# Moving the LayerNorm square from ScalarE to VectorE in an adaptive-LayerNorm transformer block

## What was changed

The square of a tile is computed by VectorE as x times x, where ScalarE's Square activation did it. VectorE's instruction stands at the same place of the emitted program and waits for the same events as the cast (the tile's load and the last reading of `xbf` and `xsq`). The statistics matmuls wait for both marks.

```diff
-        em.op("scalar", lambda s: s.activation(xbfb[:, :], x_src_ap, AF.Copy),
-              waits=w_cast, inc=True)
-        s_c2 = em.op("scalar", lambda s: s.activation(xsqb[:, :], x_src_ap, AF.Square),
-                     inc=True)
-        state["cast_mark"] = s_c2
+        s_c1 = em.op("scalar", lambda s: s.activation(xbfb[:, :], x_src_ap, AF.Copy),
+                     waits=w_cast, inc=True)
+
+        def _sq(v):
+            with nc.allow_low_precision(reason="bf16 x^2 operand for LN variance stats"):
+                return v.tensor_tensor(xsqb[:, :], x_src_ap, x_src_ap, ALU.mult)
+        v_sq = em.op("vector", _sq, waits=list(w_cast), inc=True)
+        em.drain("vector")
+        state["cast_mark"] = s_c1
+        state["sq_mark"] = v_sq
 
     def emit_ln_piece(x_src_ap, dst_fn, cvec, svec_col, prow_s, prow_q, state, rows_b, pbc, t1b, xbfb, xsqb, fill_fn=None, fill_fn2=None, precast_fn=None):
-        w_mm = [state["cast_mark"], misc["CG"]]
+        w_mm = [state["cast_mark"], state["sq_mark"], misc["CG"]]
```

## What the kernel has to compute

```python
mod = (_silu(L0_c) @ L0_wmod).reshape(L0_c.shape[0], 6, 1, -1)
sa, ca, ga, sb, cb, gb = (mod[:, 0], mod[:, 1], mod[:, 2], mod[:, 3], mod[:, 4], mod[:, 5])
ga = (2 * (ga >= 0) - 1) * jnp.maximum(jnp.abs(ga), 0.25)
gb = (2 * (gb >= 0) - 1) * jnp.maximum(jnp.abs(gb), 0.25)
h = _layernorm(x, axis=-1) * (1 + ca) + sa
x = x + ga * _L0_attn_ref(h, L0_attn_W_Q, L0_attn_W_K, L0_attn_W_V, L0_attn_W_O)
h = _layernorm(x, axis=-1) * (1 + cb) + sb
x = x + gb * _L0_ffn_ref(h, L0_ffn_gate_w, L0_ffn_w_gate, L0_ffn_w_up, L0_ffn_w_down, L0_ffn_sh_gate, L0_ffn_sh_up, L0_ffn_sh_down, L0_ffn_se_gate_w)
```

## The kernel as it stood

| | |
|---|---|
| lowest measured time before | 4172.33 us |
| profiled execution: its own time, its span | 4170.14 us, 4168.6 us |
| PE / DVE / ACT / POOL busy, share of the span | 81% / 27% / 15% / 11% |
| LN1: first and last square on ScalarE start | 148.4 us and 503.1 us |
| LN2: first and last square on ScalarE start | 2244.7 us and 2356.2 us |
| an `xl` load, 1024 KB, from issue to landing (median) | 10.4 us |
| DMA busy in the first five slices of 104.2 us, tenths | 9 8 6 5 5 |

### Profiler output for the unedited kernel

The page is one execution under the profiler, slowest core; times in us unless marked ns, Lnnn a source line. Parts: engine busy times, 40 slices in busy tenths (PEclk is TensorE's granted clock), DMA queues, the critical chain, the costliest instruction groups (busy, mean ns, idle before and its releaser), DMA issues. The chain is left out here.

```text
span 4168.6 us, 46287 instructions; the slowest of 8 cores (4150.7 to 4168.6 us)
## 1 busy us (share of the span) xinstructions
PE 3366.9 (81%) x14394; PEld 1368.2 (33%) x14394; DVE 1119.4 (27%) x2039; ACT 640.0 (15%) x1312; POOL 469.3 (11%) x891
## 2 busy tenths in 40 slices
PE   3433378888888888888886269999999999999997
PEld 0222222222222222222233124444444444444443
DVE  0244422222222222222223522122231222212212
ACT  0223222222222222222212210000000000000000
POOL 1100000000000000000000003122121221211211
PEclk8666677777777777777787589999999999999999
DMA  9865511010111101010122026454554544554544
GB/s 209 139 134 125 121 31 16 16 16 16 16 16 20 21 16 16 16 21 16 16 38 39 0 41 88 73 73 75 77 77 71 75 75 74 76 84 64 79 74 117
DMA packets 128926, 246.51 MB, mean 59 GB/s; under 512 B 15681, under 2 KB 56770, under 8 KB 126402
## 3 DMA queue, kind: packets, MB, share of 16 engines
q0 software_dynamic: 125824, 209.92, 32.6%
q1 hardware_dynamic: 2882, 33.63, 2.2%
HBM read 444.94 MB, written 8.39 MB: 109 GB/s over the span
## 5 line engine op out<-in xcount | busy, mean ns | idle before, releaser
L588 PE MATMUL pacc<-h_full,rA 128*128 128x512 bf16 x2560 | 599.8, 395 | 14.5 <-DMA rA<-wk 14.4
L1293 PE MATMUL pdn<-ysb,rD 128*128 128x512 bf16 x2560 | 567.6, 385 | 15.3 <-DVE ysb L1237 15.3
L1183 PE MATMUL px<-h,rA 128*128 128x512 bf16 x2560 | 568.1, 380 | 0.8 <-ACT comb L347 0.8
L1208 PE MATMUL px<-h,rA 128*128 128x512 bf16 x2560 | 565.6, 379 | 0.0
L588 PEld LDWEIGHTS pacc<-h_full,rA 128*128 128x128 bf16 x2560 | 256.1, 101 | 343.6 <-issue 70.4
L1293 PEld LDWEIGHTS pdn<-ysb,rD 128*128 128x128 bf16 x2560 | 253.1, 99 | 328.3 <-issue 36.4
L1225 DVE TENSOR_TENSOR ysb<-x1s,px 128x1024 bf16<-128x1024 bf16 x80 | 97.7, 1221 | 960.6 <-PE px L1208 960.6
L1183 PEld LDWEIGHTS px<-h,rA 128*128 128x128 bf16 x2560 | 251.0, 98 | 305.0 <-issue 4.7
L1208 PEld LDWEIGHTS px<-h,rA 128*128 128x128 bf16 x2560 | 250.5, 98 | 302.1
L1303 DVE SCALAR_TENSOR_TENSOR x_own<-pdn,gbcl,x_own 128x512 f32<-128x512 f32 x320 | 240.2, 751 | 338.8 <-PE pdn L1293 338.8
L1197 ACT ACTIVATE x1s<-px 128x1024 bf16<-128x1024 f32 x80 | 81.9, 1024 | 1480.8 <-PE px L1183 1480.8
(11 more groups left out here) (153 smaller groups left out, 2431.8 us busy)
## 6 DMA issues: line engine op xcount, KB each, us to landing
rB<-wmodA POOLq DMA_DIRECT2D x96, 512.0 KB, 10.2
rA<-wg POOLq DMA_DIRECT2D x128, 256.0 KB, 4.8
rA<-wu POOLq DMA_DIRECT2D x128, 256.0 KB, 4.7
rD<-wd POOLq DMA_DIRECT2D x256, 128.0 KB, 5.9
xl<-ximg SPq DMA_DIRECT2D x16, 1024.0 KB, 10.4
rA<-wk POOLq DMA_DIRECT2D x32, 256.0 KB, 4.6
rA<-wq POOLq DMA_DIRECT2D x32, 256.0 KB, 4.8
rA<-wv POOLq DMA_DIRECT2D x32, 256.0 KB, 4.6
```

Source lines behind the costliest of these rows:

```text
L588: t.matmul(pacc[:, bank * 512:bank * 512 + 512], ub[:, (dc % 8) * 128:(dc % 8) * 128 + 128], moving_fn(dc, qtr), start=(dc == 0), stop=(dc ...
L1183: lambda t, ub=ub, dc=dc, half=half: t.matmul(px1[:, half * 512:half * 512 + 512], ub[:, (dc % 8) * 128:(dc % 8) * 128 + 128], h2[:, dc * ...
L1208: lambda t, ub=ub, dc=dc, half=half: t.matmul(px3[:, half * 512:half * 512 + 512], ub[:, (dc % 8) * 128:(dc % 8) * 128 + 128], h2[:, dc * ...
L1293: t.matmul(pdn[rot][:, :], ub[:, dloc * 128:dloc * 128 + 128], ysb[:, hc * 1024 + th * 512: hc * 1024 + th * 512 + 512], start=(hc == 0), ...
```

## A guess before measuring

It took loops through ScalarE and VectorE to bound the LayerNorm stages, with the tile's load also on the first stage's loop. Savings of 14 + 29 = 43 us off 4172 us gave a forecast of 4130 us, range 4115 to 4160.

## On the chip

New time over old: 0.9889, so faster.

The changed kernel takes 4129.72 us at the lowest, where the kernel before had 4172.33; the median of all its 11 runs is 4140.92. The ratio to the time before is 0.9889, 95% interval 0.9864 to 0.9915: 1.1% faster. Runs in which the cores of a die were disturbed (up to 4500 us) are left out of every comparison here.

A forecast was written before the change was run, and what follows sets the result against it.

The forecast's parts named there:

- a slot of 1.80 us: Second LayerNorm stage: with the square off ScalarE's queue ahead of the broadcast-row copy, VectorE's multiply comes 1.80 us earlier per tile.
- The sum: Both LayerNorm stages: 14 + 29 = 43 us off 4172 us, about 1%.
- The price on VectorE: Moved square: 2292 ns estimated from a same-shape tensor_tensor; 2.3 us in idle time against 2.4 for cast and copy.
- The danger named: Square and cast reading one tile: slower if the square exceeds 4.6 us; at 8 us, 4256 us; chance of slower 0.02.
- Second stage, 14 us forecast: Second LayerNorm stage, loop through ScalarE and VectorE: 1.80 us earlier per tile, eight casts, about 14 us.
- First stage, 29 us forecast: First LayerNorm stage, loop through load, ScalarE and VectorE: some 1.8 us per tile, 16 tiles, about 29 us.
- the loads would let the gain through: First stage: DMA shared with modulation weights, busy half to two thirds, passes the gain; if loads set the pace, 4158 us.

## Review

### Why the prediction was right

**Where the gain came from.** The change gained 1.1% because it took the square, a slot of 1.80 us, out of ScalarE's queue ahead of the copy of the broadcast rows, for which VectorE's multiply, the next step of every tile, was waiting. The prediction said so, and the traces show it at its size: a tile of the second LayerNorm stage went from 16.65 to 14.85 us. That it is the place in the queue, and not the other engine, is shown by leaving the square on ScalarE but behind that copy: a tile of the second stage then takes 14.86 us. (That kernel's 0.982 of the time before, against 0.989, has a second cause: in the first stage its tile loads landed in 8.1 us instead of 9.9.)

The Trainium skill, "PSUM — Partial Sum Buffer", section "Engine vs sequencer instructions", says that the queues of ScalarE and VectorE are strictly first in, first out. The trace agrees: before the change the broadcast matmul was done at 2288.68 us (2288.10 + 0.58), and the copy of it started at 2291.36, when ScalarE had gone through the cast and the square.

```profile
2288.10 0.58 PE L344 MATMUL pdn<-rowbf,ones_row_bf 1*128 1x512 bf16 x1 [9.37 <-ACT rowbf L416]
```

**The sum.** The prediction added 14 us for the second stage and 29 us for the first, 43 in all; the stages gave 13.2 and 27.1, 40.3 in all. That the lowest time, 4129.72 us, is the forecast 4130 almost to the digit is chance: the runs compared spread over 15 us.

**The price on VectorE.** The prediction took 2.3 us from the multiply of the same shape; the square measured 2292 ns. It expected the square to end just ahead of the copy, 2.3 us against 2.4; in the traces VectorE is still idle for 0.64 us (first stage) and 0.80 us (second) between the square and the multiply. In the second stage the square starts 0.62 us before the cast; in the first, a copy of the modulation product stands between the cast and the awaited copy. With the square done twice on VectorE a tile of the second stage took 16.67 us and the whole gain was gone (ratio 1.0018), so the moved work is free only up to that slack.

The Trainium skill, "VectorE: DVE Perf Modes", section "The TRN2 errata — SBUF-src ops pay a fixed extra latency per instruction", gives (N+151)/0.96 ns for an f32 tensor_tensor add, 2291 ns at N = 2048. An estimate by that gives the square the same price; the trace agrees, with 2292 ns for a multiply that writes bf16.

**The danger named, that cast and square hold each other up when they read one tile together,** did not show: in the first stage the cast took a mean of 1909 ns before the change and 1909 ns beside the square, and the square 2292 ns, as long as the multiply.

**Second stage, 14 us forecast, 13.2 measured.** The step that is off is the count of eight squares at 1.80 us each. A copy has the next tile's square ahead of it, and the last tile's copy has none, so only seven slots were to be had. The first square, now beside the first cast instead of behind it, gained about 0.6 us more. From the first cast to the first multiply the time fell from 15.80 to 13.37 us, a slot and those 0.6 us; with the square left on ScalarE behind the copy it fell to 14.01, the slot alone. Six more slots of 1.80 us add 10.8, and together that is 13.2.

**First stage, 29 us forecast, 27.1 measured.** The loop ran as told (last piece on VectorE, load of the freed buffer, cast, copies, multiply), and taking the square off it shortened a tile by 1.69 us on average (23.23 to 21.54), a little under 1.80. The forecast counted sixteen slots, but here too the last tile's copy had no square ahead of it; fifteen slots of 1.80 us are 27.0. That the loads would let the gain through was right: they landed as late as before (9.9 us both times), so earlier loads are not where the gain came from. With the change in the second stage alone a tile of the first kept 23.39 us.

**What the prediction's reason missed.** It trusted the loads because the DMA engines were busy half to two thirds of the stage. The share says nothing on the one load that is on the loop: its landing turned on which load went out first. With the modulation weight loads held until the tile's load was issued, and nothing else moved, the landing fell from 9.9 to 6.0 us, a tile from 21.54 to 17.70 us, and the kernel took 4076.5 us where the kernel before took 4176.4 on the same chip (two runs). And in the changed kernel the copy still stands behind a cast that waits for the next tile's load. With cast and square both left on ScalarE but behind the copy, a tile took 15.82 us and the kernel 0.967 of the time before. The load landed in 7.4 us there, 2.5 us sooner, and how much of the gain is that and how much the place of the cast was not separated.

### What to carry to other kernels

Where one engine waits for a short copy, look at what stands ahead of that copy in its own engine's queue: work for the next tile, and above all work that waits for a load, belongs behind it. Reordering on the same engine gave here all that moving the work to another engine gave, and needs no idle time on that other engine. And when a load is on a tile's loop, issue it before bulk loads that nobody waits for yet; the mean busy share of the DMA did not show this.

### What was unexpected of the hardware

A 1024 KB tile load landed in 9.9, 8.1 or 6.0 us (means over the cores) by its place among four weight loads of another queue, 512 KB each: issued in the median 1.7 us after the first of them, 0.05 us after it, or 0.47 us ahead of all. That is a spread as large as twice the instruction that the change moved.

By these traces it is the order that counts, and hardly the lead (medians over all cores, from the fourth tile on). With the square late on ScalarE the order changed from tile to tile: the 49 loads that went out first landed in 6.0 us, the 40 that went out 0.2 us or more behind the first weight load in 10.3. A lead of the weights of 1.7 us (the changed kernel) or 3.2 us (the square done twice) cost no more: 9.8 and 9.9 us. Being first by more did not help either: with cast and square both behind the copy the tile's load went out 2.3 us ahead and landed in 7.2 us, later than the 6.0 with 0.47 us. Only holding the weights changed the order by itself; why the order costs nearly 4 us stays open.

The price of going second was small for the weights. On core 5 their own median landing went from 10.2 to 11.1 us. TensorE stood idle longer for them, 74.8 us in all before its modulation matmuls where it was 63.8, but VectorE's idle time before its multiplies stayed (12.3 us against 12.5).
